# Where GpSimd normalises the next image, and where the transform's matmuls stand, in a Trainium2 kernel of 48 ODE steps

## The diff under test

In a MID step GpSimd's normalisation (one small multiplication and 16 operations on 112x112) moves from ahead of the powers of Z2 and Y of slot 0 to behind them, ahead of the seam copies of phase 3; its power stays where it was; GpSimd then waits for its end. `half_mean` moves from piece 3 to piece 6 of phase 1, and `half_post` stands behind the third `products` instead of the second. In all steps the statistics matmul of Z2 moves from round 3 to round 8 of piece 1 in phase 2, and from round 3 to round 5 of piece 1 in phase 3. The transform's eight bursts in phase 3, which stood at the starts of pieces 1 to 8, stand at the places of `DCT_ROUNDS`. ScalarE's and VectorE's work of phase 3 is put in another order to match.

```diff
+DCT_ROUNDS = (((1, 0), (1, 9)), ((3, 2), (3, 10)), ((5, 0), (5, 8)), ((6, 4), (8, 0)))
...
                 last.then_inc(xn_done, 1)
+                pool.wait_ge(xn_done, n - HALVES + 1)
...
                     half_rsqrt(HALVES * (g + 1) + s, m0)
-                    normalise_half(HALVES * (g + 1) + s)
...
                 pows = rsqrt_of(*((IY, 1) if kind == FIVE else (Y, 0)))
+                if kind == MID:
+                    normalise_half(HALVES * (g + 1) + s)
                 seam(0, conv_at(g, s, 3), fixes + 2, pows)
...
                 copied(0)
                 evacuate(0, 0, 3, 0, c)
+                copied(1)
                 state_part(1, 0, True)
-                copied(1)
                 state_part(1, 1, True)
                 evacuate(0, 0, 3, 1, c)
                 copied(2)
                 state_part(1, 2, True)
+                state_part(1, 3, True)
+                copied(3)
                 evacuate(0, 0, 3, 2, c)
-                copied(3)
                 evacuate(0, 0, 3, 3, c)
-                state_part(1, 3, True)
...
                 products_of(1, 1)
-                if kind == MID:
-                    half_post(hn, stats_before(g, s, kind) + STATS[MID].index((X0, 0)))
...
                 products_of(1, 2)
+                if kind == MID:
+                    half_post(hn, stats_before(g, s, kind) + STATS[MID].index((X0, 0)))
                 split_for(2, 3)
...
-                update(1, lambda: euler(1, 0))
+                update(1, (lambda: added(0)) if kind == MID else lambda: euler(1, 0))
+                if kind == MID:
+                    euler(1, 0)
+                stats_of(3, 0)
                 euler(1, 1)
+                split_for(4, 0)
+                added(1)
                 euler(1, 2)
-                added(0)
-                stats_of(3, 0)
-                split_for(4, 0)
-                euler(1, 3)
-                added(1)
                 split_for(4, 1)
                 stats_of(3, 1)
-                added(2)
+                euler(1, 3)
                 split_for(4, 2)
...
+                added(2)
+                split_for(4, 3)
                 stats_of(3, 2)
+                stats_of(3, 3)
                 added(3)
-                stats_of(3, 3)
-                split_for(4, 3)
...
                 if kind == MID:
-                    between[3, 0] = lambda: half_mean(hn, stats_before(g, s, kind) + STATS[MID].index((X0, 0)))
+                    between[6, 0] = lambda: half_mean(hn, stats_before(g, s, kind) + STATS[MID].index((X0, 0)))
...
-                between = {(1, 3): lambda: statistics_of(Z2, 0)}
+                between = {(1, 8): lambda: statistics_of(Z2, 0)}
...
-                between = {(1, 3): lambda: statistics_of(Z2, 1)}
+                between = {(1, 5): lambda: statistics_of(Z2, 1)}
                 if kind == MID:
-                    for b in range(NBATCH):
-                        between[1 + 2 * b, 0] = lambda b=b: rows_of(b)
-                        between[2 + 2 * b, 0] = lambda b=b: dct_columns(b, NBATCH * hn + b, dps)
+                    for b, at in enumerate(DCT_ROUNDS):
+                        between[at[0]] = lambda b=b: rows_of(b)
+                        between[at[1]] = lambda b=b: dct_columns(b, NBATCH * hn + b, dps)
```

## What the kernel has to compute

```python
def odefunc(t, y):                                   # group norm, 32 groups of one channel each
    h = relu(_group_norm(y, gn1_w, gn1_b));  h = _concat_conv(t, h, conv1_w, conv1_b)   # 3x3, 32 (+1) -> 32
    h = relu(_group_norm(h, gn2_w, gn2_b));  h = _concat_conv(t, h, conv2_w, conv2_b)
    return _group_norm(h, gn3_w, gn3_b)

x = x + dct2(_gn(x))              # x: (16, 32, 112, 112) f32; two 112x112 matrices from both sides
y = _gn(x)
for t in (0, 1/6, ..., 5/6):      # six Euler steps
    y = y + odefunc(t, y) / 6
return x + y
```

## Where the time went without the edit

| | us |
|---|---|
| time, median of 3 runs | 3929.45 (3923.02 to 3934.27) |
| profiled execution's own time | 3909.36 |
| its span in the profile | 3907.5 |
| TensorE matmul busy | 3088.8 (79%) |
| VectorE busy | 2692.2 (69%) |
| ScalarE busy | 2493.3 (64%) |
| GpSimd busy | 771.4 (20%) |
| mean granted TensorE clock | 0.912 of full speed |

### Its profile

How to read it: one execution, slowest core, us unless ns; L and a number is a source line. 1 busy time by engine, 2 the same in 40 slices (tenths; PEclk the granted TensorE clock), 3 DMA queues, 4 the chain that set the end, 5 groups by cost and what they waited for, 6 DMA issues and landing times.

```text
span 3907.5 us, 148776 instructions
## 1 busy us (share of the span) xinstructions
PE 3088.8 (79%) x61716; PEld 2534.1 (65%) x61716; DVE 2692.2 (69%) x6177; ACT 2493.3 (64%) x3867; POOL 771.4 (20%) x1405
## 2 busy tenths in 40 slices
PE   3587788787887887887887888887888887888884
PEld 3566666666676666666666666666666666677773
DVE  6576676667767767676767677767676776767783
ACT  0465568556676667766676566856668665687774
POOL 4022211222122221222212222122211222111111
PEclk7799989989899998999989999889998999999997
DMA  3300023111331131312303213031131211321113
GB/s 79 75 19 19 19 52 86 43 43 43 60 85 43 43 80 24 85 48 80 60 2 96 74 44 60 19 109 43 44 60 44 85 43 43 60 62 50 53 44 100
DMA packets 368749, 217.32 MB, mean 56 GB/s; under 512 B 353152, under 2 KB 353520, under 8 KB 366064
## 3 DMA queue, kind: packets, MB, share of 16 engines
q1 hardware_dynamic: 368112, 207.63, 21.2%
HBM read 104.85 MB, written 77.07 MB: 47 GB/s over the span
## 4 chain that ended last, share of the span: by engine, by line
PE 25%; issue 24%; ACT 19%; DVE 17%; POOL 10%; DMA 1%; SPq 1%; DVEq 0%; POOLq 0%; ACTq 0%
PE cps L1426 20%; ACT z L651 7%; ACT z L681 6%; POOL xn L550 5%; DVE y L1077 3%; ACT hb L680 3%; POOL m L540 2%; PE dps L1534 2%; DVE bni L1114 1%; PE dps L1542 1%; DVE ha L1073 1%; SPq L432 1%; ACT unread_z L671 1%; DVE bn L1122 1%; POOL small L497 1%
## 5 line engine op out<-in xcount | busy, mean ns | idle before, releaser
L1426 PE MATMUL cps<-ha,w 64*64 64x392 f16 (+1 forms) x27648 | 1470.6, 358 | 345.7 <-ACT z L651 194.0
L1426 PEld LDWEIGHTS cps<-ha,w 64*64 64x64 f16 x27648 | 1101.3, 113 | 591.8 <-issue 398.2
L651 ACT ACTIVATE z<-cps,bias_now 128x784 f32<-128x784 f32 (+2 forms) x1056 | 765.1, 740 | 1010.0 <-PE cps L1426 1005.0
L1426 PE MATMUL cps<-hb,w 64*64 64x392 f16 x27648 | 1299.3, 338 | 12.6 <-DVE hb L1073 7.8
L1426 PEld LDWEIGHTS cps<-hb,w 64*64 64x64 f16 x27648 | 1067.7, 109 | 148.5 <-issue 18.3
L497 POOL TENSOR_TENSOR small<-small,half 128x1 f32<-128x1 f32 x304 | 167.7, 552 | 1949.0 <-DVE small L1004 1363.1
L1103 DVE BATCH_NORM_STATS2 bnt<-z 128x6 f32<-128x392 f32 (+1 forms) x768 | 389.6, 550 | 133.7 <-ACT z L651 133.7
L1073 DVE TENSOR_TENSOR ha<-z,ha 128x784 f16<-128x784 f32 x384 | 373.0, 971 | 103.6 <-ACT z L681 100.0
L1073 DVE TENSOR_TENSOR hb<-z,hb 128x784 f16<-128x784 f32 x384 | 375.1, 977 | 92.9 <-ACT z L681 80.8
L681 ACT ACTIVATE z<-y,small 128x784 f32<-128x784 f32 x320 | 326.3, 1031 | 119.8 <-DVE small L1060 119.8
L681 ACT ACTIVATE z<-z,small 128x784 f32<-128x784 f32 x384 | 396.1, 1031 | 0.0
(11 more groups left out here) (161 smaller groups left out, 2631.4 us busy)
## 6 DMA issues: line engine op xcount, KB each, us to landing
xa<-x_dram SPq DMA_DIRECT2D x128, 196.0 KB, 5.0
y<-xa SPq DMA_DIRECT2D x16, 1568.0 KB, 7.5
y_dram<-y SPq DMA_DIRECT2D x128, 196.0 KB, 4.7
xs<-in_x_dram SPq DMA_DIRECT2D x31, 784.0 KB, 9.9
x_dram<-x1s SPq DMA_DIRECT2D x30, 784.0 KB, 5.9
fin<-y_dram SPq DMA_DIRECT2D x30, 784.0 KB, 9.4
fin<-x_dram SPq DMA_DIRECT2D x28, 784.0 KB, 8.3
out_dram<-fin SPq DMA_DIRECT2D x28, 784.0 KB, 4.4
```

The costliest lines, as they stand in the source:

```text
L651: return nc.scalar.activation(dst, src, ACT.Identity, bias=bias_now[parts, conv:conv + 1], **more)
L1426: return pe.matmul(dst, w[hin * 64:(hin + 1) * 64, kx, a, wl, :], src[:, :, 0:NA], start=(what == "X" and n == 0), stop=(what == "Y" and n ...
```

## Forecast, written ahead of the run

The prediction took the small chain between convolutions, not TensorE's matmuls, to set the end of a MID step. Its gains, 112 + 45 = 157 us, gave 3772 us, with a range of 3705 to 3860 us.

## Measured

The kernel now needs 1.7% less time.

| | before | after |
|---|---|---|
| time, median (lowest to highest), us | 3929.20 (3923.02 to 3934.27) | 3862.45 (3856.28 to 3863.61) |
| span of the profiled execution, us | 3907.5 | 3861.2 |
| mean granted TensorE clock | 0.912 | 0.905 |

The kernel is faster, by 66.8 us: the ratio is 0.9828, with a 95% interval of 0.9810 to 0.9845. The forecast was 157 us.

What follows compares the result with a forecast made beforehand.

Steps and rivals of the forecast that it cites:

- the overlap: In MID steps, GpSimd's 7.15 us of normalisation lie under the rest of phase 2, over before phase 3 reads them.
- The wait ahead of phase 3: TensorE's 6.58 us wait in MID steps, 194.0 us in all; the move gets back 28 x 4 = 112 us.
- GpSimd's root for the image half: GpSimd's own root of 3.17 us, still ahead of Z2's power, ends near 1161.3 and hardly delays Z2.
- The transform's spread bursts and the later mean: TensorE's waits for the adds (71.0 us) and the mean (62.6 us) shrink; a third to a half counted, 45 us.
- the two later statistics matmuls: Moved matmuls of Z2 count as nil: shorter waits against statistics that come a little later.
- The strongest way to the other side: Later Z2 statistics lengthen chain 1 us twice in 48 steps; GpSimd still holds phase 3; about 4000 us, slower: 0.05.

## Review

### Why the prediction was wrong

The forecast was right in direction and more than twice too large: 157 us against 66.8 measured.

- **The main cause.** The move makes GpSimd's 16 normalising operations run beside a VectorE that was busy for 11.54 of 12 us, and there they take 994 ns each instead of 461, 15.7 us per image half instead of 7.15. They end after TensorE has reached the first row burst, which waits for them once per MID step, 115.1 us in all, and runs at half clock behind the wait. Two runs show it. That VectorE is what slows them: with VectorE held back while GpSimd works, in the same place, the operations took 439 ns each. That their late end is what costs the time: with nine of the sixteen left out, so that they end before the burst, the kernel took 3688.94 us instead of about 3851 (0.9828 of the 3918.71 us of the kernel before beside it). TensorE and ScalarE are not the cause: in the kernel before, operations beside both of them and an idle VectorE took 427 to 431 ns.
- **The step that failed** is the overlap: the prediction said that the 7.15 us of normalisation "then lie under the rest of phase 2 and should be over before phase 3 reads them". In one MID step of the kernel after, the operations began at 1148.52 us; 7.15 us would have ended at 1155.67, before TensorE reached the burst at 1160.47, but they took 15.66. The 7.15 us were measured where VectorE was idle for most of them, since it was waiting for the very power that the change lets go first. It was busy there for 1.60 of 7.10 us (after the stretch's length the row has TensorE, its weight loads, VectorE, ScalarE and GpSimd):

```profile
1159.20:1166.30 7.10, 6.23 (x150) 5.56 (x154) 1.60 (x7) 2.80 (x8) 7.08 (x16) 1.00 0.01 2
```

The change ends that idle time, so the old duration could not be carried over. The sign stood in the trace of before: the first operation of each MID step, 28 of the 448, began beside a long VectorE operation and took some 925 ns, while the other 420 took 425 to 433 (ns min/median/max):

```profile
L550 POOL TENSOR_SCALAR xn<-xs,m x448: 425/430/925, 210.2 to 3313.1; 112x112 f32<-112x112 f32 x150
```

- **The wait ahead of phase 3** was given 112 us, 4 of its 6.58 us in 28 steps; it fell by 121.0 us (194.0 to 73.0). The power of Z2 does start at once (0.09 us behind its input, 5.1 before), and GpSimd's root for the image half, which still stands ahead of it, hardly delays it, as the prediction said. That the amount fits is in part luck: with the move alone this wait fell to 9.6 us, and with all the rest of the change but the move and the mean it rose to 239.9. Taking it away was not worth its length, because the next wait stood 4 us behind it: with the move alone the wait for GpSimd became 122.7 us, waits without a releaser grew by 48.4, and the kernel gained 25 us.
- **The transform's spread bursts and the later mean** were given 45 us, and the two later statistics matmuls nothing. The bursts and the statistics without the mean, with the order that goes with them, gained 44 us. The size fits; the division does not follow from it. In that run TensorE's wait for the adds fell by 25.5 us (71.0 to 45.5), but so did its wait for the products that the statistics matmuls read, by 33.0 (80.3 to 47.3), while the wait ahead of phase 3 rose by 45.9. The wait of the mean's matmul went from 62.6 to 4.6 us in the whole change, with no gain that can be told from the sum of the two parts.
- **The strongest way to the other side** named the right mechanism, GpSimd ahead of the first row burst, but paired it with later statistics that lengthen the chain by about 1 us twice in 48 steps. That would be 96 us and not the 70 that its 4000 us were made of, and it is not seen: the part that holds the later statistics is a gain.
- **A term that the sum lacked** is TensorE's clock. In the kernel before it was 0.50 in the 4.8 us behind the wait ahead of phase 3. In the kernel after it was 0.60 in the 4.2 us behind that wait, now shorter, and 0.50 in the 5.5 us behind the wait for GpSimd, both in one MID step. In the mean of the 28 MID steps the 5.5 us from the start of the first row burst had 0.98 before, 0.60 after, and 0.99 in the run with nine of the sixteen operations left out, where the wait for GpSimd was gone. So the change shortened one slow stretch and added another. TensorE's busy time for the same matmuls was 3088.8 us before, 3128.2 after and 3052.8 in that run. So a wait here costs more than its length, and a hidden normalisation would probably have been worth more than forecast: that run gained 230 us (3918.71 less 3688.94), though it does less of GpSimd's work.

The Trainium skill has the rule, on the page "SBUF — State Buffer", section "Who interferes with whom": a VectorE instruction with two SBUF inputs contends with a GpSimd instruction that reads SBUF. The trace agrees: 11 of the 13 long VectorE operations beside the normalisation of one MID step are of that kind, and GpSimd's took 994 ns beside them and 439 without. A cast, with one input, slows them as well. In another MID step of the kernel after, a normalising operation began together with a cast and took 812 ns; at its usual 0.43 us it would have ended at 1234.92, before VectorE's next operation:

```profile
L552 POOL TENSOR_SCALAR xn<-xs,m x1: 812/812/812, 1234.5 to 1234.5; 112x112 f32<-112x112 f32 x1
```

```profile
1234.49 0.59 DVE L1073 CAST ha<-z 128x784 f16<-128x784 f32 x1 [0.54 <-ACT z L685]
1235.11 1.01 DVE L1077 TENSOR_TENSOR ha<-z,ha 128x784 f16<-128x784 f32 x1
```

### What to carry to other kernels

A GpSimd duration read from a trace holds for what VectorE did beside it. Before such work is moved under another engine's, look at VectorE in the old place and in the new one: if the work was quick because VectorE was waiting for it, taking that wait away makes it slow. Look at the longest operation of the group too, not at its mean alone: here 925 against 430 ns told of it beforehand. And a wait that is taken away may be worth only the distance to the next one on the same engine; when the work that caused it is moved and not shortened, ask first who reads its result, and when.

### What was not expected of the hardware

- VectorE pays far less for the contention than GpSimd. Its subtractions took at most 1132 ns in the kernel after (981 to 983 before) and its updates of the state at most 1152 (1035 before), about a tenth to a sixth more. An operation of GpSimd stretched from a median of 432 to as much as 2752 ns. One of 2748 ns, begun at 1155.03 us, went on past the ends of two VectorE operations, at 1155.87 and 1156.76, and ended behind that of a third, at 1157.63: it was passed over at least twice.
- GpSimd's progress there follows the ends of VectorE's long operations and not its own work. All 196 normalising operations of the kernel after that took over 475 ns ended 0.14 to 0.31 us behind the end of a VectorE operation of over 450 ns. So 7 operations took 11.22 us in the run that did only seven, 1582 ns each, where 16 take 6.7 us with VectorE idle. VectorE's short operations on 128x1 did not slow them: four of GpSimd's among such, from 1160.13 us in the kernel before, took 430 to 432 ns.
- TensorE's granted clock was low twice in one MID step of the kernel after: 0.60 in the 4.2 us behind the 2.48 us that it stood ahead of phase 3, and 0.50 in the 5.5 us behind the 3.75 us that it stood ahead of the row burst. In the run with only seven operations, in a step where it did not stand at the burst, the clock was 1.00 behind the burst's start.
